# The last scan and its gating in halves, and the routing compare of a Mamba and mixture-of-experts kernel as one 16-bit operation

**Profiler page.** One profiled execution on the slowest core, in us unless ns is written; L12 is line 12 of the kernel. 1 busy time (PEld: TensorE's weight loads), 2 busy tenths in 40 slices (PEclk: granted clock), 3 DMA queues, 4 the chain that ended last, 5 costly groups with the idle time before them and its releaser, 6 DMA issues.

```text
span 315.2 us, 3263 instructions
## 1 busy us (share of the span) xinstructions
PE 274.3 (87%) x970; PEld 143.3 (45%) x970; DVE 190.1 (60%) x296; ACT 139.7 (44%) x230; POOL 173.9 (55%) x146
## 2 busy tenths in 40 slices
PE   6997598877588999997379999999999999999971
PEld 2432133332133453544233556655665656656640
DVE  1549999999989999998887322322422422323310
ACT  1259569999448766575600213113123122132220
POOL 8239548889998879974007033543506544535231
PEclk9999879999899999999687999999999999999998
DMA  7300799000041000100793012142253242332222
GB/s 218 116 0 0 231 372 374 26 0 0 0 163 37 2 0 0 66 4 1 189 374 102 19 22 45 33 69 33 37 165 50 51 69 33 48 55 33 33 21 29
DMA packets 18160, 24.59 MB, mean 78 GB/s; under 512 B 2152, under 2 KB 13168, under 8 KB 18128
## 3 DMA queue, kind: packets, MB, share of 16 engines
q1 hardware_dynamic: 12128, 17.03, 16.2%
q0 software_dynamic: 4416, 6.03, 12.0%
q10 hardware_dynamic: 1600, 1.33, 1.3%
HBM read 19.02 MB, written 6.42 MB: 81 GB/s over the span
## 4 chain that ended last, share of the span: by engine, by line
PE 54%; POOL 16%; DVE 12%; issue 8%; DMA 5%; ACT 3%; POOLq 1%; ACTq 0%; DVEq 0%
PE ps L1073 24%; PE ps L1093 11%; POOL prod L518 9%; PE ps L925 6%; DMA out<-c_rows,index 4%; PE ps L840 3%; PE ps L1085 3%; DVE w_all L1250 2%; DVE ps L1239 2%; DMA channel<-in_channel_rows 2%; PE ps L1040 2%; PE ps L1061 2%; DVE ctx_pad L1250 1%; ACT w_all L694 1%; POOL du L438 1%
## 5 line engine op out<-in xcount | busy, mean ns | idle before, releaser
L1073 PE MATMUL ps<-w_all,c_rows 128*128 (+1 forms) x184 | 86.5, 593 | 0.8 <-DVE c_rows L1441 0.7
L925 PE MATMUL ps<-prod,ident 128*128 128x512 f32 x128 | 63.9, 624 | 4.6 <-POOL prod L518 4.6
L1441 DVE COPY c_rows<-ps 128x256 f32<-128x256 f32 x23 | 9.8, 425 | 88.2 <-PE ps L1061 88.2
L795 ACT ACTIVATE prod<-ps 128x512 f32<-128x512 f32 x23 | 13.7, 597 | 108.7 <-PE ps L1073 108.7
L567 POOL DMA_INDIRECT out<-c_rows,index x15 | 23.7, 1579 | 45.3 <-ACT c_rows L809 29.5
L694 ACT ACTIVATE w_all<-delta,neg_a 128x510 f32<-128x510 f32 x64 | 42.4, 711 | 10.5 <-DVE tapw L1250 3.9
L1093 PE MATMUL ps<-w_all,c_rows 128*128 (+1 forms) x184 | 43.6, 380 | 0.8 <-ACT c_rows L801 0.8
L1073 PEld LDWEIGHTS ps<-w_all,c_rows 128*128 128x128 f32 x184 | 33.1, 190 | 24.6 <-issue 23.5
L518 POOL TENSOR_TENSOR prod<-w_all,c_rows 128x1024 f32<-128x1024 f32 x16 | 37.6, 2357 | 7.0 <-DVE w_all L1250 6.4
L1239 DVE TENSOR_TENSOR ps<-du,ps 128x1024 f32<-128x1024 f32 x32 | 38.7, 1209 | 1.1 <-PE ps L881 0.8
L545 POOL DMA_INDIRECT xg<-normed_rows,index x23 | 23.7, 1030 | 26.4 <-DVE index L1387 19.7
(11 more groups left out here) (223 smaller groups left out, 337.6 us busy)
## 6 DMA issues: line engine op xcount, KB each, us to landing
w_all<-in_w SPq DMA_DIRECT2D x24, 512.0 KB, 8.0
xs<-in_x ACTq DMA_DIRECT2D x2, 512.0 KB, 7.8
sum_rows<-xs SPq DMA_DIRECT2D x2, 512.0 KB, 5.4
normed_rows<-u SPq DMA_DIRECT2D x2, 512.0 KB, 5.0
u<-in_conv_w_t SPq DMA_DIRECT2D x1, 512.0 KB, 4.9
xg<-normed_rows,index POOLq DMA_INDIRECT x23, 2.8
ctx_pad<-in_ctx_t ACTq DMA_DIRECT2D x1, 256.0 KB, 3.4
ctx_pad<-in_ctx_t SPq DMA_DIRECT2D x1, 256.0 KB, 6.0
```

Source lines behind the costliest of these rows:

```text
L795: act.activation(g_tanh[:, s % 2], ps[:, s % 2], ACT.Tanh, scale=0.5).then_inc(s_gt, 1)
L925: mm = pe.matmul(ps[:, et], ident[:], prod[:, et, j], start=False, stop=final and j == 1, skip_group_check=True)
L1073: mm = pe.matmul(ps[:, bank + s % 2], xgt[:, s % 2, k * P:(k + 1) * P], weights_of(e, at + k * I, I), start=(k == 0), stop=(k == HK - 1))
```

**Timings so far.**

- time, median of 3 (lowest, highest): 317.1 us (316.99, 317.27)
- the profiled execution's own time: 317.08 us
- its span: 315.2 us
- TensorE busy: 274.3 us (87%), granted clock 0.964 on average
- VectorE, GpSimd, ScalarE busy: 190.1, 173.9, 139.7 us
- gathers of slot rows, issue to landing: 23, median 2.8 us

**Computes.**

```python
# a state-space block over ctx (4 x 256 tokens, 256 channels, 16 states), gated by the normed x
state = state * dA + (d_t * u_t)[..., None] * B_t[:, None, :]   # one step of the scan over 256 tokens
y_t = jnp.einsum('ben,bn->be', state, C_t)                      # product with C, summed over the states
...
y = (y + D[None, :, None] * u) * jax.nn.silu(z)                 # gating by z = layernorm(x)
x = x + y
...
# a routed block of 8 experts over the 1024 tokens, two experts for each
xn = layernorm(x)
logits = 30.0 * jnp.tanh(xn @ w_gate / 30.0)
probs = softmax(logits)
_, idx = jax.lax.top_k(probs, 2)
for e in range(8):
    h = silu(xn @ w1[e]) * (xn @ w3[e])
    out = out + h @ w2[e] * weights[:, e:e + 1]                 # weight 0 where e was not picked
x = x + out
```

**Patch.** The last scan (second channel half of the last group) is made in two scans of one state each; its product with C, its sum and its gating follow in two parts. in_row and in_slot are laid out with the pick innermost, and each is built by one 16-bit operation against an operand that GpSimd fills earlier (row_of_pick, 128 x 2048, during the first pair's scan; slot_of_pick, 128 x 384, at the start). TensorE reads its operands of the token list and of the weight list out of the new layout, in steps of 16 elements. The unread products are 21 and 18 instead of 22 and 15.

```diff
+        row_of_pick = dt_lo[:].rearrange("p q t -> p (q t)").bitcast(F16).rearrange("p (r a) -> p r a", a=NA)
+        slot_of_pick = sb("slot_of_pick", [P, S24, NA], F16)
...
-        row_slot = sb("row_slot", [P, 2, NA])
-        mark = sb("mark", [P, NT, TOPK])
-        in_slot = sb("in_slot", [P, NA, S24])
-        marks = sb("marks", [P, NA, S24], F16)
-        in_row = du[...].bitcast(F16).rearrange("p (a r) -> p a r", a=NA)
+        row_slot = sb("row_slot", [P, 2, NA], F16)
+        mark = sb("mark", [P, NT, TOPK], F16)
+        in_slot = sb("in_slot", [P, S24, NA], F16)
+        marks = sb("marks", [P, S24, NA], F16)
+        in_row = du[...].bitcast(F16).rearrange("p (r a) -> p r a", a=NA)
...
# GpSimd
+            pool.tensor_copy(slot_of_pick[:], iota_s[:].unsqueeze(2).to_broadcast((P, S24, NA))).then_inc(s_sconst, 1)
...
-                            pool.tensor_tensor(prod[:, et], states[par][et], c_rows[:, par], ALU.mult).then_inc(s_prod, 1)
+                            if n == PAIRS * N2 * ET - 1:
+                                pool.tensor_tensor(prod[:, et, 0], states[par][et][:, 0], c_rows[:, par, 0], ALU.mult).then_inc(s_prod, 1)
+                                pool.wait_ge(s_state, n + 2)
+                                pool.tensor_tensor(prod[:, et, 1], states[par][et][:, 1], c_rows[:, par, 1], ALU.mult).then_inc(s_prod, 1)
+                            else:
+                                pool.tensor_tensor(prod[:, et], states[par][et], c_rows[:, par], ALU.mult).then_inc(s_prod, 1)
...
+                        if n2 == 3:
+                            pool.wait_ge(s_dt, PAIRS * ET)
+                            pool.tensor_copy(row_of_pick, iota_r[:].unsqueeze(2).to_broadcast((P, P, NA))).then_inc(s_pick, 1)
...
# TensorE
-                    pe.wait_ge(s_yg, ET * p + et + 1)
                     for t in range(TT):
                         b, half = t // 2, t % 2
+                        if half == 0:
+                            pe.wait_ge(s_yg, ET * p + et + 1 + (b if p and et else 0))
...
-                            for et in range(ET):
-                                sum_products(n2, et)
+                            sum_products(n2, 0)
+                            for j in range(2):
+                                pe.wait_ge(s_prod, ET * n2 + 2 + j)
+                                mm = pe.matmul(ps[:, 1], ident[:], prod[:, 1, j], start=False, stop=(j == 1), skip_group_check=True)
+                            mm.then_inc(s_sum, 1)
...
-            keep_warm(22)
+            keep_warm(21)
...
-                mm = pe.matmul(ps[:, 0, 0:S24], in_row[:, a], marks[:, a], start=(a == 0), stop=(a == NA - 1))
+                mm = pe.matmul(ps[:, 0, 0:S24], in_row[:, :, a], marks[:, :, a], start=(a == 0), stop=(a == NA - 1))
...
-                    mm = pe.matmul(ps[:, 5, 0:3 * S24], in_row[:, a], weight_marks[:, a].rearrange("p c s -> p (c s)"),
+                    mm = pe.matmul(ps[:, 5, 0:3 * S24], in_row[:, :, a], weight_marks[:, a].rearrange("p c s -> p (c s)"),
...
-            keep_warm(15)
+            keep_warm(18)
...
# VectorE
+            def scan(n, par, et, js):
+                dve.tensor_tensor_scan(states[par][et][:, js]..., decay[:, et, js]..., ps[:, 2 + 2 * et:4 + 2 * et][:, js]...,
+                                       0.0, ALU.mult, ALU.add).then_inc(s_state, 1)
...
-                            dve.tensor_tensor_scan(states[par][et]..., decay[:, et]..., ps[:, 2 + 2 * et:4 + 2 * et]...,
-                                                   0.0, ALU.mult, ALU.add).then_inc(s_state, 1)
+                            if n == PAIRS * N2 * ET - 1:
+                                scan(n, par, et, slice(0, 1))
+                                scan(n, par, et, slice(1, 2))
+                            else:
+                                scan(n, par, et, slice(0, 2))
...
-                did(dve.tensor_tensor(in_slot[:], iota_s[:].unsqueeze(1).to_broadcast((P, NA, S24)),
-                                      row_slot[:, 1].unsqueeze(2).to_broadcast((P, NA, S24)), ALU.is_equal))
-                for a in range(NA):
-                    did(dve.tensor_scalar(in_row[:, a], iota_r[:], row_slot[:, 0, a:a + 1], None, ALU.is_equal))
+                did(dve.tensor_tensor(in_slot[:], slot_of_pick[:], row_slot[:, 1].unsqueeze(1).to_broadcast((P, S24, NA)),
+                                      ALU.is_equal))
+                dve.wait_ge(s_pick, 1)
+                did(dve.tensor_tensor(in_row, row_of_pick, row_slot[:, 0].unsqueeze(1).to_broadcast((P, P, NA)),
+                                      ALU.is_equal))
...
-                dve.tensor_tensor(marks[:], in_slot[:], mark[:]....unsqueeze(2).to_broadcast((P, NA, S24)),
+                dve.tensor_tensor(marks[:], in_slot[:], mark[:]....unsqueeze(1).to_broadcast((P, S24, NA)),
                                   ALU.mult).then_inc(s_marks, 1)
...
-            gate_y(PAIRS - 1, 1)
+            dve.wait_ge(s_sum, PAIRS * N2 * ET)
+            for b in range(2):
+                dve.scalar_tensor_tensor(yg[:, 3, b], ps[:, 1, b * L:(b + 1) * L], 0.5, gz[:, 1, b, 1],
+                                         ALU.mult, ALU.mult).then_inc(s_yg, 1)
```

More of the change, by code:

```diff
@@ L169, in xattn_ffn @@
         row_slot_int = sb("row_slot_int", [P, 2, NA], I32)
-        row_slot = sb("row_slot", [P, 2, NA])
-        mark = sb("mark", [P, NT, TOPK])
-        in_slot = sb("in_slot", [P, NA, S24])
-        marks = sb("marks", [P, NA, S24], F16)
-        in_row = du[:, 0:2].rearrange("p n t -> p (n t)").bitcast(F16).rearrange("p (a r) -> p a r", a=NA)
+        row_slot = sb("row_slot", [P, 2, NA], F16)
+        mark = sb("mark", [P, NT, TOPK], F16)
+        in_slot = sb("in_slot", [P, S24, NA], F16)
+        marks = sb("marks", [P, S24, NA], F16)
+        in_row = du[:, 0:2].rearrange("p n t -> p (n t)").bitcast(F16).rearrange("p (r a) -> p r a", a=NA)
         index = sb("index", [P, S24], I32)
@@ L275, in xattn_ffn @@
         s_rconst = sem("router_constants_built")
+        s_pick = sem("rows_of_picks_ready")
         s_sconst = sem("slot_constants_built")
@@ L348, in _ @@
                 if g == 0:
-                    sp.wait_ge(s_state, PAIRS * N2 * ET)
-                    sp.wait_ge(s_prod, PAIRS * N2 * ET)
+                    sp.wait_ge(s_state, PAIRS * N2 * ET + 1)
+                    sp.wait_ge(s_prod, PAIRS * N2 * ET + 1)
                     sp.wait_ge(s_gz, PAIRS)
@@ L415, in _ @@
             pool.tensor_copy(shifted_e[:], shifted_e_int[:]).then_inc(s_sconst, 1)
+            pool.tensor_copy(slot_of_pick[:], iota_s[:].unsqueeze(2).to_broadcast((P, S24, NA))).then_inc(s_sconst, 1)
             def split_bc():
-                pool.wait_ge(s_sconst, 2)
+                pool.wait_ge(s_sconst, 3)
                 pool.wait_ge(s_rconst, 18)
@@ L1025, in _ @@
                 over_state_pairs(pe, p, sums)
-            pe.wait_ge(s_state, PAIRS * N2 * ET)
+            pe.wait_ge(s_state, PAIRS * N2 * ET + 1)
             turn_y(1)
@@ L1228, in gate_y @@
                                          gz[:, p, :, et], ALU.mult, ALU.mult).then_inc(s_yg, 1)
+            def scan(n, par, et, js):
+                dve.tensor_tensor_scan(states[par][et][:, js].rearrange("p j t -> p (j t)"),
+                                       decay[:, et, js].rearrange("p j b l -> p (j b l)"),
+                                       ps[:, 2 + 2 * et:4 + 2 * et][:, js].rearrange("p j t -> p (j t)"),
+                                       0.0, ALU.mult, ALU.add).then_inc(s_state, 1)
             for p in range(PAIRS):
@@ L1249, in scans @@
                                 dve.wait_ge(s_prod, n - (2 * ET - 1))
-                            dve.tensor_tensor_scan(states[par][et].rearrange("p j t -> p (j t)"),
-                                                   decay[:, et].rearrange("p j b l -> p (j b l)"),
-                                                   ps[:, 2 + 2 * et:4 + 2 * et].rearrange("p j t -> p (j t)"),
-                                                   0.0, ALU.mult, ALU.add).then_inc(s_state, 1)
+                            if n == PAIRS * N2 * ET - 1:
[3 more added lines that the diff above has]
+                                scan(n, par, et, slice(0, 2))
                             if n2 == N2 + 1 and et == 0:
@@ L1346, in list_slots @@
                 all_done()
-                dve.wait_ge(s_sconst, 2)
+                dve.wait_ge(s_sconst, 3)
                 did(dve.tensor_tensor_scan(slots_to[:], one_e[:], slots_of[:], 0.0, ALU.mult, ALU.add))
@@ L1376, in list_slots @@
                                       row_slot[:, 0].rearrange("p (t c) -> p t c", c=TOPK), ALU.subtract))
-                did(dve.tensor_tensor(in_slot[:], iota_s[:].unsqueeze(1).to_broadcast((P, NA, S24)),
-                                      row_slot[:, 1].unsqueeze(2).to_broadcast((P, NA, S24)), ALU.is_equal))
-                for a in range(NA):
```

(7 more changed lines are left out.)

**After the run.** The edit saved 0.57% of the run time.

The changed kernel takes 315.24 us (median of 6 runs, 315.02 to 315.80) against 317.19 us before: a ratio of 0.9943 with a 95% interval of 0.9920 to 0.9967, 1.95 us less. In a second series it took 315.12 us against 316.70, a ratio of 0.9959 (0.9947 to 0.9971). The span of the profiled execution went from 315.2 to 313.2 us.

A forecast was written before the change was run, and what follows sets the result against it. Bound: the serial stretch from last scan to first slot, 142 to 171 us. Halves (1.2 us), compares (2.0 us) and unread products allow the first slot about 3.5 us earlier; gain 2.4 to 3.7, predicted 314.0 us, range 312.8 to 316.2.

The forecast's parts named there:

- The halves, 1.2 us: Last scan, product and sum in halves: sum ends near 147.1 instead of 148.46 us, gating about 1.1 us earlier; 1.2 taken.
- The compares, 2.0 us at two elements per cycle: VectorE's sixteen compares (2.62 us) become one of about 1.1 us; with the two smaller operations this saves 2.0 us.
- The gather "issued 3.2 us earlier", and the first slot about 3.5 us earlier: End of the serial stretch: gather issued 3.2 us earlier and VectorE's weight list allow the first slot about 3.5 us earlier.
- The unread products, "the clock may stay high and the 18 take 3.8 us": TensorE: the 21 end near 161.6 us as marks are ready; the 18 take 3.8 us, or 5.7 if the clock falls.
- GpSimd's copy at no cost: GpSimd's added copy takes about 1.8 us and fits in 2.0 us of idle time around it: no cost.
- The way to the other side, weight loads 0.2 us longer each: Token and weight lists: 32 loads stepping 16 elements, each 0.2 us longer, would give about 320 us; chance of slower 0.08.

**Why the prediction held, and where it missed.**

The prediction gave 314.0 us with a range of 312.8 to 316.2; the kernel took 315.24 us, and 315.12 in a second series. The direction and the range held; the gain was 1.6 to 1.95 us where 3.1 was forecast, and lies below the 2.4 to 3.7 us that the forecast's own steps gave. The range held because it was wider than that sum.

The main cause of the measured outcome: the stretch from the last scan to the first slot is all in series, and the change made it 1.9 to 2.7 us shorter (profiles: 29.62 us before, 26.92 and 27.72 after). 0.8 to 1.7 us of this come from the halves ahead of the residual add, 1.0 to 1.1 us from the part behind it. There the shorter compares did not bring the first gathered rows sooner: counted from the residual add, these landed after 19.1 us before and after 19.2 to 19.3 us in the changed kernel. What went is a wait for TensorE. Before, it sat idle for 1.89 us ahead of the token list, its clock fell, and the 15 unread products behind the list took 4.94 us and ended 1.4 us after the rows had landed. With the shorter compares it went on to the list at once, the clock stayed up, and the unread products ended before the rows landed. Where the last scan was halved and the compares stayed long, the clock stayed up as well, the 15 products took 3.40 us, and the rows were turned 19.2 us after the residual add instead of 20.4. That the gain reaches the end of the kernel hangs on the 18 unread products: with 15 in their place the time was 316.70 us and the gain was no longer measurable.

- **The halves, 1.2 us.** Measured were 1.68 us in one profile and 0.78 in another. The forecast took the sum as following the product at once. That holds only where TensorE's clock stays up near 129 us. In seven of the nine profiles with the halves it fell there after sixteen products of 8 columns (in the second series the granted clock was 0.56 from 129 to 132.5 us); TensorE then lags, the sum starts late, and half of the gain is gone. The kernel before does not pay for that lag, since its sum waits for the whole product anyway: 8.18 and 8.17 us from the last scan to the residual add with the clock up and down.
- **The compares, 2.0 us at two elements per cycle.** Measured were 1.88 us from the start of the slot compare to the end of the marks (3.77 us before, 1.89 after); the operation over 2048 elements took 1.22 us. The page "VectorE: DVE Perf Modes" of the Trainium skill gives about 1,224 ns for 2048 bf16 elements at two per cycle (section "Side-by-side: where the cycles go for N=2048 bf16"); the trace agrees.
- **The gather "issued 3.2 us earlier", and the first slot about 3.5 us earlier.** This is the step that failed. Against the last scan the gather started 2.0 us earlier in one profile (24.37 us after it before, 22.33 after) and 1.2 us in another, and the first slot 2.7 and 1.9 us. Two things were left out. The token list itself grew from 0.56 to 0.99 us in the chain. Its weight loads now step 16 elements and took 0.168 us each instead of 0.096; for the weight list, whose loads step the same way, dense reading brought the list from 0.96 to 0.52 us. And the gather found a new wait: the store of the normed rows, which it reads, took 8.07 us among the loads of the last two experts and landed after the index was ready. With those loads issued after the first rows, the store took 3.0 us, the gather landed in 2.9 us instead of 3.4, and the stretch from the residual add to the first slot fell from 20.4 to 19.5 us. That is as short as with the short compares alone, without the halves (19.53 us), where the store landed before the index was ready. So a DMA that had been off the path took back 0.9 us of what the compares gave.
- **The unread products, "the clock may stay high and the 18 take 3.8 us".** The clock did stay up (granted clock 1.00 from 163.1 to 167.0 us; 17 records took 4.04 us, against 4.94 us for 15 before at 0.65). In the kernel before, their length had counted, since the rows waited for their end; in the changed kernel the rows landed later than they ended. There their worth is that they shorten the idle time ahead of the first slot. With 15 and 1.52 us of idle time the first eight products took 5.37 us at a granted clock of 0.60; with 18 and 1.06 us of idle time, 3.67 us. The forecast had no term for that. The first count, 21 or 22, showed no effect on the time to the first slot in the traces.
- **GpSimd's copy at no cost.** It took 1.90 us (forecast 1.8), and the first scan starts 111.80 us before the last with the copy and 111.78 without it.
- **The way to the other side, weight loads 0.2 us longer each.** The step is real, but costs 0.07 us per load (0.096 to 0.168 us), about 0.45 us per list, and only the token list lies ahead of the first slot. The page "Advanced Engine Details and Errata" of the Trainium skill says that an access that falls into another 16-byte line of SBUF each time pays a penalty (section "SBUF Cachelines"); a step of 16 two-byte elements does that, and the trace agrees. VectorE pays for the new layout too: its operation that spreads the weights over the marks took 2.23 us instead of 1.35, off the path.

What stays open: whether the executions of 317 to 318.4 us of the changed kernel with 22 and 15 unread products all lose their time in the first slot, since the one that was profiled took 315.13 us; and why the short compares alone, with the counts 22 and 15, gained 1.91 us from the residual add to the first slot but only 0.5 us in the median. The loss with 15 unread products may be the reason for both; no run shows it.

**What to carry to other kernels.**

Before a shortened chain is priced, each input of the step behind it must be dated, DMA included: here a store that had landed in time came last as soon as the index came earlier, and took back 0.9 us of 1.9. Work that nobody reads is judged by where it ends: before the change it ended 1.4 us after the rows had landed and held them up, and with too little of it the idle time ahead of the next real work was followed by a lower clock (5.37 us instead of 3.67 for the first eight products). Its count has to be fitted again after every change of that wait. When the layout is turned so that one engine can take two elements per cycle, the engine that reads the result in steps gives part of it back: 0.45 us here, of 1.5 us won.

**What the hardware showed that was not expected.**

TensorE's clock fell after 1.52, 1.89 and 3.02 us of idle time and stayed up after 1.06 and 1.27 us, in neighbouring versions of one kernel. It also fell in some executions and not in others after a run of sixteen products of 8 columns (1.85 us), with TensorE counted as busy throughout the run. With eight unread products in place of 18, on an engine that otherwise waits, the kernel took 317.96 us instead of 315.12 in the median, on two chips on which the kernel before took 316.84 and 316.70 us.
